# Two-layer cross-attention: keys in memory by group, partition, high/low, batch and token, stored in one transfer per unit

## The edit

The DRAM tensor `keys` gets another order of axes. Before, one key unit was stored in two transfers (high, low), each with four runs of 308 bytes (77 tokens) per partition; now it is one transfer with two runs of 1232 bytes (4 batches of 77 tokens) per partition. The semaphore `k_out` counts 16 per unit instead of 32. The loads of the attention block read the same runs of 77 tokens, from their new places.

```diff
-    keys = [nc.dram_tensor(f"keys{i}", (B, P, 2, G, L), F32, kind="Internal").ap() for i in range(2)]
+    keys = [nc.dram_tensor(f"keys{i}", (G, P, 2, B, L), F32, kind="Internal").ap() for i in range(2)]
...
-                for hl in range(2):
-                    sp.dma_start(keys[0 if j == K0 else 1][h * NB_H:(h + 1) * NB_H, :, hl, m, :].rearrange("b p l -> p b l"),
-                                 kst[i % K_RING][:, hl, :].bitcast(F32).rearrange("p (b l) -> p b l", l=L)).then_inc(k_out[i % K_RING], 16)
+                dst = keys[0 if j == K0 else 1][m, :, :, h * NB_H:(h + 1) * NB_H].rearrange("p e b l -> p e (b l)")
+                sp.dma_start(dst, kst[i % K_RING][:].bitcast(F32)).then_inc(k_out[i % K_RING], 16)
...
-                sp.wait_ge(k_out[r], 32 * len(range(r, len(kunits), K_RING)))
+                sp.wait_ge(k_out[r], 16 * len(range(r, len(kunits), K_RING)))
...
-                        act.wait_ge(k_out[i % K_RING], 32 * (i // K_RING))
+                        act.wait_ge(k_out[i % K_RING], 16 * (i // K_RING))
...
-                             keys[layer][m - B * layer, rows, :, g, :]).then_inc(key_in[g], 16)
+                             keys[layer][g, rows, :, m - B * layer]).then_inc(key_in[g], 16)
```

## The program it belongs to

```
q = x @ Wq;  k = ctx @ Wk;  v = ctx @ Wv            # per layer, heads of 32
probs = softmax(q k^T / sqrt(32)); out = probs @ v  # layer 0: 77 keys
# layer 1: 73 text keys as above; 4 image keys (W_k_ip), their scores plus 0.5 * the cosine of
#   probs @ ctx_text with ctx_ip, a softmax of their own, times a mask, then @ v_ip, added
x = out @ Wo + bo + x                               # each layer
```

## Baseline

| | |
|---|---|
| time, median of 3 runs | 1364.56 us (1356.24 to 1368.15) |
| profiled execution, span | 1369.3 us |
| PE busy | 1279.6 us (93%) |
| DVE, ACT, POOL busy | 909.3, 590.3, 443.9 us |
| context block's matmuls | 6.84 to 191.0 us |
| `keys<-kst` transfers | x40 (20 units, two transfers each), median 9.9 us to landing, longest 21.2 |
| ACT waiting for `keys<-kst` (copies to `kst`) | 36.9 us, 10 times |
| `a_key_bd<-keys` | 320, 19.2 KB, median 2.2 us to landing |
| DMA share and rate, 0 to 50 / 50 to 100 / 100 to 150 / 150 to 200 us | 0.86 / 0.93 / 0.88 / 0.66; 204 / 256 / 202 / 192 GB/s |
| DMA packets in all | 108701, of these under 512 bytes 54123 |

### One profiled run, no edit

How to read it: one execution, slowest core, us unless ns; L and a number is a source line. 1 busy time by engine, 2 the same in 40 slices (tenths; PEclk the granted TensorE clock), 3 DMA queues, 4 the chain that set the end, 5 groups by cost and what they waited for, 6 DMA issues and landing times.

```text
span 1369.3 us, 24499 instructions
## 1 busy us (share of the span) xinstructions
PE 1279.6 (93%) x7925; PEld 1057.2 (77%) x7925; DVE 909.3 (66%) x1853; ACT 590.3 (43%) x980; POOL 443.9 (32%) x912
## 2 busy tenths in 40 slices
PE   7989988999999999999999899898998989989987
PEld 7988986777777777777877777687776877777764
DVE  3425337666666666665787787777877778778773
ACT  3324315444444444444444444444444444444442
POOL 1211004333232333323343443434434334343331
PEclk9999999999999999999999999999999999999999
DMA  8978932132231322235161211212212022120121
GB/s 252 146 275 201 274 105 59 44 107 67 85 90 51 107 64 87 90 90 165 43 182 28 79 39 41 77 37 51 66 32 87 22 66 67 25 85 19 46 70 39
DMA packets 108701, 121.80 MB, mean 89 GB/s; under 512 B 54123, under 2 KB 72539, under 8 KB 108319
## 3 DMA queue, kind: packets, MB, share of 16 engines
q1 hardware_dynamic: 103807, 98.24, 26.4%
q0 software_dynamic: 4768, 22.02, 5.0%
HBM read 82.95 MB, written 37.26 MB: 88 GB/s over the span
## 4 chain that ended last, share of the span: by engine, by line
PE 40%; issue 22%; POOL 16%; DVE 5%; ACT 1%; POOLq 1%; DVEq 0%; ACTq 0%
PE a_proj_ps L1185 23%; PE a_s_ps L1099 6%; PE a_t_ps L1119 5%; POOL a_e L729 4%; PE a_o_ps L1162 4%; POOL x_hl L721 3%; POOL a_yx L744 2%; POOL a_dot L753 2%; POOL a_y L748 2%; POOL a_yx L742 2%; POOL a_yx L746 2%; PE a_g_ps L1135 1%; DVE a_fused L1004 1%; PE a_o_ps L1144 1%; DVE a_prod L976 1%
## 5 line engine op out<-in xcount | busy, mean ns | idle before, releaser
L729 POOL TENSOR_TENSOR a_e<-a_e,a_den 128x616 f32<-128x616 f32 (+1 forms) x160 | 191.5, 1197 | 613.0 <-DVE a_den L959 613.0
L1185 PE MATMUL a_proj_ps<-x_hl,wq_hl 128*128 128x512 f32 x1200 | 310.0, 400 | 3.2 <-PEq L118 3.2
L1185 PE MATMUL a_proj_ps<-a_o_hl,wo_hl 128*128 128x512 f32 x1155 | 303.6, 402 | 4.1 <-DVE a_o_hl L932 4.1
L1185 PEld LDWEIGHTS a_proj_ps<-x_hl,wq_hl 128*128 128x128 f32 x1200 | 218.4, 190 | 53.4 <-issue 15.2
L1185 PEld LDWEIGHTS a_proj_ps<-a_o_hl,wo_hl 128*128 128x128 f32 x1155 | 208.6, 190 | 55.0 <-issue 13.4
L876 ACT ACTIVATE a_pT<-a_t_ps 96x1024 f32<-96x1024 f32 x160 | 162.8, 1018 | 103.1 <-PE a_t_ps L1119 103.0
L950 DVE TENSOR_REDUCE a_den<-a_e 128x8 f32<-128x616 f32 (+1 forms) x160 | 124.5, 778 | 116.3 <-ACT a_e L894 116.3
L1135 PEld LDWEIGHTS a_g_ps<-a_gm,a_pT 96*128 96x128 f32 x1280 | 167.8, 193 | 25.0 <-DVE a_prod L976 9.6
L942 DVE TENSOR_REDUCE a_row_max<-a_s_ps 128x8 f32<-128x616 f32 (+1 forms) x160 | 124.6, 779 | 86.9 <-PE a_s_ps L1099 86.9
L1099 PE MATMUL a_s_ps<-a_key_bd,a_q_hl 128*128 128x308 f32 x960 | 176.8, 320 | 4.0 <-DVE a_q_hl L1058 3.4
L1119 PEld LDWEIGHTS a_t_ps<-a_ident,a_e 128*96 128x96 f32 x1280 | 141.9, 129 | 48.3 <-issue 36.8
(11 more groups left out here) (100 smaller groups left out, 1232.7 us busy)
## 6 DMA issues: line engine op xcount, KB each, us to landing
a_res<-xT SPq DMA_DIRECT2D x40, 256.0 KB, 3.2
x1T<-a_outs SPq DMA_DIRECT2D x40, 256.0 KB, 3.2
a_xraw<-x1T SPq DMA_DIRECT2D x40, 256.0 KB, 2.8
a_xraw<-xT SPq DMA_DIRECT2D x35, 256.0 KB, 2.8
a_res<-x1T SPq DMA_DIRECT2D x35, 256.0 KB, 2.9
outT<-a_outs SPq DMA_DIRECT2D x35, 256.0 KB, 3.1
keys<-kst SPq DMA_DIRECT2D x40, 154.0 KB, 9.9
a_key_bd<-keys SPq DMA_DIRECT2D x320, 19.2 KB, 2.2
```

The source lines that it names most:

```text
L729: nc.gpsimd.tensor_tensor(v, v, r.unsqueeze(3).to_broadcast([P, 2, HG, keys_of(layer)]), ALU.mult).then_inc(prob_done, 1)
L1185: mm = nc.tensor.matmul(bank, w[:, a, k, c * P:(c + 1) * P], rhs[:, b, k, :], start=(k == 0 and a == b == 0), stop=(k == k_of - 1 and a == 1))
```

## Forecast, written ahead of the run

Until about 191 us TensorE's matmuls bound the context block, except for two weight waits. 1364.6 - 6.1 (first gap) - 5 (second gap) = 1353.5 us, 8 in 10 between 1348 and 1362.

## On the chip

The edit hardly moved the run time (-0.45%).

| | kernel before | changed kernel |
|---|---|---|
| median of 19 runs each | 1360.43 us (1356.13 to 1368.15) | 1353.49 us (1350.05 to 1360.62) |
| profiled execution, span | 1369.3 us | 1350.8 us |
| start of the attention block's matmuls | 194.22 us | 180.57 us |
| span less that start | 1175.1 us | 1170.2 us |
| key stores | x40, median 9.9 us to landing | x20, median 7.8 us |

The ratio is 0.9955 with a 95% interval of 0.9938 to 0.9972: 6.1 us faster by the ratio, 6.9 us by the medians. The profiled execution of before has a span above every one of its 19 times (1369.3 against at most 1368.15 us), so the 18.5 us between the two spans are not the gain.

The account below looks back on a forecast made before the run.

Parts of the forecast that it names:

- everything after the context block stayed: After 191 us: everything, the key loads with their 308-byte runs included, was forecast to stay as it was.
- The two waits go, with the slow matmuls behind them: Context block, TensorE's two waits for split weights: gaps cost 6.1 and 7.4 us; 6.1 and about 5 us go.
- The second term: Wait ahead of layer 1's second key chunk: weight lands some 4 us earlier, about 5 of 7.4 us go.
- The first load asked for 8 us sooner: Layer 0's last key copy at 48 instead of 56.7 us, second value weight requested some 8 us sooner; 6.1 us go.
- Landing near 4 us instead of 9.9: Key stores in the context block: with 256 packets a unit instead of 1024, landing near 4 us instead of 9.9.
- Short packets as such: Context block's key stores: 20 units of 1024 small packets while DMA engines are full; the change leaves 256 a unit.
- The size of the gain: Whole kernel: 6.1 us from the first gap and 5 us from the second, taken off 1364.6 us.
- The way to the other side: Context block: 3.2 MB split-weight write starts some 9 us sooner, onto the second gap's weight load; about 1368 us, no own chance.
- the 9 us feared: Context block: how much sooner the 3.2 MB write of split weights might start if stores finish early.
- a second gap: Context block, 4.57 us wait ahead of layer 1's second key chunk; the opposing case had it doubled.

## Looking back

### Why the prediction was right in its time and too large in its gain

The main cause of the measured outcome: the key stores, in short runs that start at uneven places, took the DMA engines' time from the weight loads beside them. The change cut their packets from 20480 to 5120 and put their starts at multiples of 1232 bytes, the engines' busy share of the first 200 us went from 0.83 to 0.64 (166 to 128 us of all sixteen), the stores came through sooner, the weights were there before their turn or 4 us sooner, and two waits of TensorE, 4.84 and 4.57 us, shrank to nothing and 0.48 us. The median went from 1360.43 to 1353.49 us. The kernel before had both waits in all four of its profiles (2.38 to 4.88 us and 3.83 to 5.88 us); in three profiles of kernels with runs of 1232 bytes, one from each comparison, the first is gone and the second is 0.21 to 0.48 us. With short runs of 308 bytes in the new order and rows of 78 places, the kernel took 1369.5 us on a chip where the changed kernel took 1355.5 and the kernel before 1360.3, the share was 0.86 and both waits were back. So it is not the new order of the axes that gained. Nor is it the places read later: the time behind the start of the attention block is 1170.9 to 1175.1 us in four profiles of the kernel before and 1170.2 and 1174.7 us in two of the changed kernel, so everything after the context block stayed, as the prediction had it. One transfer instead of two is not it either: with high and low stored apart the attention block started at 180.87 us, the changed kernel's start to 0.3 us.

- **The two waits go, with the slow matmuls behind them: right.** The prediction had 6.1 us for the first and about 5 of 7.4 us for the second. In the profiles they gave 6.2 and 6.8 us. The granted clock, 0.74 behind the second wait before (140 to 150 us) and 0.83 around the first (70 to 80 us), is 1.00 in the same stretches after. The second term was too small: the load landed 4.1 us sooner, as forecast (4 us), which is the wait but for 0.48 us, and with a wait that short the 2.7 us of slow matmuls behind it went whole; the forecast had kept 2.4 us of the two.
- **The first load asked for 8 us sooner: right in its time, only half right in what holds it.** The last key copy of layer 0 came at 48.51 us (forecast 48), the value weight was asked for at 53.19 instead of 61.40 us. But the prediction gave ScalarE's waiting for a free key buffer, 36.9 us in all, as a cause of the late splits. With a fourth key buffer and the old stores that copy came at 50.96 us, and TensorE's first wait was 7.90 us where the kernel before has 4.88 on the same chip, because ScalarE then stood 13.06 us before a value store; the time was 1374.1 us against 1371.8. That ScalarE's waiting for stores holds up the splits is borne out by this: the split came right behind the value copy. But it is not the key buffers that set it. The waiting moved to the next store, and with the old order of axes and even starts ScalarE still waited 37.6 us for key stores while both waits of TensorE were gone but for 0.58 us. What has to fall is the load that the stores put on the DMA engines.
- **Landing near 4 us instead of 9.9: wrong.** The median was 7.8 us for a whole unit; with high and low stored apart, transfers of the size of before, it was 6.3 us. The key stores still run beside weight loads of 1.0 to 1.6 MB, which come over another queue. The forecast let the landing shrink with the number of the stores' own packets, a quarter of them. ScalarE's wait for them fell from 36.9 to 19.3 us only, and as the 37.6 us just named show, even that fall was not what counted.
- **Short packets as such: a part of the reason.** The prediction put the whole price on the number of packets. With the old order of axes, the same number of packets and the rows padded from 77 to 80 places (320 bytes, so that every row starts at a multiple of 64 bytes of the tensor), the kernel took 1355.7 us where the changed one took 1355.5 and the kernel before 1360.3, all on one chip: 4.6 of the 4.8 us. The engines' share was 0.70. The kernel before was not profiled in that comparison, and its four profiles from the others have 0.79 to 0.84; an estimate from these: even starts alone freed 18 to 28 us of DMA time, long runs and the new order 12 us more. The key weight that ends the second wait tells the same: from issue to split it took 9.7 to 11.7 us in the four profiles of the kernel before, 6.4 us with even starts in the old order, 6.1 to 6.3 us with long runs. In the new order even starts did less: with short runs the share was 0.86 uneven and 0.79 even and the key weight took 11.1 and 9.5 us, though these two profiles are of two chips, and long runs brought 0.64. The padding makes the starts of the later reads even too, but the time went ahead of them: attention started at 184.6 us, with 1170.9 us behind it. The change has both: a quarter of the runs, and starts at multiples of 1232 bytes (not of 64). How much each would give by itself was not taken apart, as no kernel here stored long runs that start at odd multiples of 4 bytes.
- **The size of the gain: too large, 11 us against 6.9.** The failed step is the base and the one trace taken as typical. The forecast took 11.1 us from 1364.6, the median of three runs; 19 runs have it at 1360.4. And the profiled execution of before was slower than all 19 timed ones, with long waits: four profiles of that kernel had the attention block start at 194.2, 197.0, 191.0 and 188.7 us, three profiles with runs of 1232 bytes at 180.6 to 180.9. Base and gain were both too large by 4.2 us and cancelled, so the forecast time, 1353.5 us, came out to the digit by chance. Behind the start the six profiles of these two kernels need 1170 to 1175 us. From that, an estimate: an execution of before with the median's span (about 1358.5 us) starts attention between 183.5 and 188.5 us, 3 to 8 us later than the changed kernel, and the 6.9 us between the medians are among these. No profile caught such an execution, so it stays an estimate.
- **The chip counts too.** The change gained 6.9 us in the first comparison and 4.8 us when it was timed again; on another chip, high and low stored apart gained 14.9 us. The difference is the kernel before, 1371.8 us there against 1360.3; the kernels with long runs took 1356.9 and 1355.5 us (the changed kernel itself was not timed on that other chip). What slows short uneven runs more on that chip was not found.
- **The way to the other side (the 3.2 MB write of split weights meets the key weight): did not happen.** That write was issued 13 us sooner, at 128.02 instead of 141.08 us, more than the 9 us feared, but the key weight's split had begun at 126.76 us. The write met the value weight behind it instead: ScalarE waited 6.92 us for that weight where it had waited 2.60 us, and TensorE did not wait. The 1368 us given for this way are also too low by the prediction's own terms: 1364.6 us and a second gap of 4.6 us more make 1369.2 us, and 1372 us with the slow matmuls behind it.

The Trainium skill, DMA: Bandwidth & Descriptors, Specifications, has 512 bytes as the least transfer for the full rate and says that below it the DMA engine reads, modifies and writes. By that rule 308-byte runs should stay dear wherever they start. The traces agree only in part: with the same 308-byte runs in the old order, even starts brought the share from 0.79 to 0.84 down to 0.70 and the time from 1360.3 to 1355.7 us; runs of 1232 bytes have 0.64 and 1355.5 us. The measurement decides: in the old order the start of a run of 308 bytes mattered more than its length. In the new order, where even starts left the share at 0.79 and the length did more, the runs do not speak against the rule.

### What to carry to other kernels

When DMA engines are full in a stretch but move 200 GB/s instead of 400, look for the transfer that fills them with packets, even if it is not the one anybody waits for: here a store paid for by the loads beside it. Before changing a layout, try padding the short rows so that they start at multiples of 64 bytes; it is one number in the code, and in the old order it gave here what the new order with long runs gave (4.6 against 4.8 us). And take the gain from several executions on the same chip: the waits that one trace of a stretch with full DMA engines shows (here 2.4 to 4.9 us for the same wait of the same kernel) belong to that execution and chip.

### What was not expected of the hardware

- Uneven against even starts of 308-byte runs written to DRAM, with the count, order of issue and bytes the same: 1360.3 against 1355.7 us in the old order of axes (4.6 us, on one chip). In the new order 1369.5 us uneven and 1362.0 us even, on two chips whose kernel before differs by 11.5 us the other way, so the ratios 1.0054 and 0.9927 are the better comparison.
- Short runs cost more where the rows of one partition for four batches lie next to each other (the new order) than where they lie far apart (the old): ratio 1.0054 against 1 uneven, on one chip (rows of 78 against 77 places), and shares of 0.79 against 0.70 even, on two chips. No run tested why.
- Whether 16 or 32 bytes would do instead of 64 stays open: the changed kernel's own runs start at multiples of 1232 bytes, which is 16 times 77.
- The time behind the start of attention moves by 4 to 5 us with the same program. Spells of a few us in which the granted clock falls to 0.50 come at nearly the same places in layer 1 (near 885 and 1060 us in all four profiles of the kernel before), and each of the four has two or three more, at places that differ (near 770, 1125, 1210 or 1320 us), where TensorE had just waited 2.1 to 2.5 us. That these spells make the difference in time was not tested.
